# Moving two small ScalarE operations ahead of exponentials, and a small VectorE pair ahead of a copy, in a fused four-layer kernel

## What was changed

On ScalarE, the copy of group G's second values goes ahead of unit 0's two groups of exponentials. On ScalarE again, the exponential that makes the weights `en` goes ahead of the last unit's exponentials of `CT` (`combined(7)`). On VectorE, the two operations that make that exponential's input (a minimum and a difference) go ahead of the copy of the last unit's spread sums. No operation is added, dropped or changed.

```diff
                 copy_states(second_group)
+                copy_second_values(second_group)
                 slot_sums(0, 0)
                 slot_sums(0, 1)
-                copy_second_values(second_group)
                 for u in range(UNITS):
                     dispatch(u)
 ...
                         copy_sums(u)
                         for j in range(2):
                             slot_sums(u + 1, j)
+                    else:
+                        act.wait_ge(s["en0"], 1)
+                        nc.scalar.activation(en[:, :], en[:, :], ACT.Exp).then_inc(s["en"], 1)
                     combined(u)
                     if u == 0:
                         norm.shift(act, nc, X, XN, 1).then_inc(s["xn1"], 1)
-                act.wait_ge(s["en0"], 1)
-                nc.scalar.activation(en[:, :], en[:, :], ACT.Exp).then_inc(s["en"], 1)
 ...
-                copy_last_sums()
                 dve.wait_ge(s["mt"], UNITS)
                 v.tensor_tensor(mt[:, :], by_half(nmn)[:, :, 0], by_half(nmn)[:, :, 1], ALU.min).then_inc(s["mt"], 1)
                 dve.wait_ge(s["mt"], UNITS + 1)
                 v.tensor_tensor(by_half(en), mt[:, :].unsqueeze(2).to_broadcast([P, 2 * NSEQ, 2]), by_half(nmn), ALU.subtract).then_inc(s["en0"], 1)
+                copy_last_sums()
                 copy_slots(UNITS - 1)
```

## The computation

```python
x = x + attn0(layernorm(x)); x = x + dense_mixture(layernorm(x))
x = x + delta_rule(layernorm(x))           # "second values" belong here: the second half of each sequence
# fourth layer
logits = einsum('bnd,esd->bnes', xn, se)   # xn: normalised tokens, se: normalised slot embeddings
dispatch = softmax(logits, axis=1)         # over the tokens: "slot sums" are its denominators
combine = softmax(logits.reshape(B, N, -1), axis=-1)   # over all slots, in two halves with a maximum each
slots = einsum('bnd,bnes->besd', xn, dispatch)
gate = gelu(einsum('besd,edf->besf', slots, Wg) + bg)
up = einsum('besd,edf->besf', slots, Wu) + bu
eout = einsum('besf,efo->beso', gate * up, Wd) + bd
x = x + einsum('bns,bso->bno', combine, eout)
```

## The kernel as it stood

| what | value |
|---|---|
| median of 3 runs | 389.48 us (373.01, 389.48, 395.99) |
| the profiled execution's own time | 374.55 us |
| its span (slowest core, core 2) | 372.8 us; the cores 370.2 to 372.8 us |
| granted TensorE clock, mean of a core | 0.991 to 0.998 |
| TensorE matmul busy | 349.5 us (94%) |
| VectorE, ScalarE, GpSimd busy | 258.5, 226.0, 184.9 us |
| chain that ended last | PE 61%, DVE 15%, ACT 5%, issue 4%, POOL 2% of the span |

### Profiler output for the unedited kernel

One profiled execution on the slowest core, in us unless ns is written; L12 is line 12 of the kernel. 1 busy time (PEld: TensorE's weight loads), 2 busy tenths in 40 slices (PEclk: granted clock), 3 DMA queues, 4 the chain that ended last, 5 costly groups with the idle time before them and its releaser, 6 DMA issues.

```text
span 372.8 us, 6108 instructions; the slowest of 8 cores (370.2 to 372.8 us)
## 1 busy us (share of the span) xinstructions
PE 349.5 (94%) x2067; PEld 275.5 (74%) x2067; DVE 258.5 (69%) x617; ACT 226.0 (61%) x466; POOL 184.9 (50%) x223
## 2 busy tenths in 40 slices
PE   6999898999999999999999889989899999999994
PEld 2534476767687777878788779977667786999993
DVE  6656689999978556477675686655677786745655
ACT  3778979567779665697754380113496867535321
POOL 2001456467777677767785306401346665744401
PEclk9899999999999999999999999999999999999998
DMA  6791084000000000000000199100020000000002
GB/s 161 177 268 46 2 267 135 2 0 1 2 2 2 0 0 2 1 1 2 0 0 2 30 309 294 47 0 3 16 99 2 1 2 0 4 0 2 2 0 58
DMA packets 18942, 18.07 MB, mean 48 GB/s; under 512 B 2720, under 2 KB 15360, under 8 KB 18784
## 3 DMA queue, kind: packets, MB, share of 16 engines
q1 hardware_dynamic: 18768, 17.62, 16.5%
q10 hardware_dynamic: 144, 0.07, 0.1%
HBM read 17.15 MB, written 0.52 MB: 47 GB/s over the span
## 4 chain that ended last, share of the span: by engine, by line
PE 61%; DVE 15%; ACT 5%; issue 4%; POOL 2%; POOLq 0%; DVEq 0%; ACTq 0%
PE bank L132 7%; PE bank L134 7%; PE bank L133 7%; PE bank L2048 4%; PE bank L2064 4%; PE bank L1935 3%; PE bank L1748 3%; PE bank L1044 2%; PE bank L1046 2%; PE bank L1045 2%; DVE m_hs L1356 2%; PE bank L1856 2%; PE bank L1759 2%; PE bank L1858 1%; PE bank L1857 1%
## 5 line engine op out<-in xcount | busy, mean ns | idle before, releaser
L1221 POOL TENSOR_TENSOR m_hT_low<-m_hs,m_hT_high 128x512 fp32r<-128x512 f32 x63 | 85.3, 1358 | 42.0 <-ACT m_hT_high L1148 41.9
L1356 DVE TENSOR_TENSOR m_hs<-m_hs,bank 128x512 f32<-128x512 f32 x64 | 43.5, 682 | 34.9 <-ACT m_hs L1142 23.2
L1148 ACT CAST m_hT_high<-m_hs 128x512 fp32r<-128x512 f32 x64 | 39.5, 618 | 16.2 <-DVE m_hs L1356 16.2
L1142 ACT ACTIVATE m_hs<-bank 128x512 f32<-128x512 f32 x64 | 38.3, 598 | 11.1 <-PE bank L134 10.9
L2210 ACT ACTIVATE second_work<-bank,kept_bg 128x256 f32<-128x256 f32 x32 | 13.3, 470 | 25.6 <-PE bank L134 25.6
L2486 DVE SCALAR_TENSOR_TENSOR second_work<-bank,kept_bu,second_work 128x256 f32<-128x256 f32 x32 | 13.9, 479 | 17.3 <-ACT second_work L2210 17.2
L1044 PE MATMUL bank<-m_hT_high,down_high 128*128 128x512 f32 x60 | 23.9, 399 | 0.2 <-DVE stage L1364 0.2
L1045 PE MATMUL bank<-m_hT_low,down_high 128*128 128x512 f32 x60 | 23.6, 393 | 0.0
L1046 PE MATMUL bank<-m_hT_high,down_low 128*128 128x512 f32 x60 | 23.5, 392 | 0.0
L2048 PE MATMUL bank<-wd,second_work 128*128 128x128 f32 x128 | 17.1, 276 | 1.0 <-DVE second_work L2486 1.0
L1171 ACT COPY spread<-bank 128x512 f32<-128x512 f32 x16 | 9.4, 587 | 13.9 <-PE bank L998 13.8
(11 more groups left out here) (562 smaller groups left out, 1093.3 us busy)
## 6 DMA issues: line engine op xcount, KB each, us to landing
stage<-in_w_gate_dram SPq DMA_DIRECT2D x8, 256.0 KB, 4.6
stage<-in_w_up_dram SPq DMA_DIRECT2D x8, 256.0 KB, 5.2
stage<-in_w_down_dram SPq DMA_DIRECT2D x8, 256.0 KB, 6.8
wg<-in_Wg_dram SPq DMA_DIRECT2D x1, 2048.0 KB, 11.9
wu<-in_Wu_dram SPq DMA_DIRECT2D x1, 2048.0 KB, 18.3
second_work<-in_bd_dram SPq DMA_DIRECT2D x1, 1024.0 KB, 4.9
const<-in_const_dram SPq DMA_DIRECT2D x1, 704.0 KB, 6.9
se<-in_slots_dram SPq DMA_DIRECT2D x1, 512.0 KB, 8.7
```

Source lines behind the costliest of these rows:

```text
L1142: nc.scalar.activation(hs[m % DEPTH][:, :], gate_bank[m % 2][:, :], ACT.Silu).then_inc(s["silu"], 1)
L1148: nc.scalar.copy(hT[m % DEPTH][0][:, :], hu[m % DEPTH]).then_inc(s["hh"], 1)
L1221: nc.gpsimd.tensor_tensor(hT[m % DEPTH][1][:, :], hu[m % DEPTH], hT[m % DEPTH][0][:, :].bitcast(F32), ALU.subtract).then_inc(s["h"], 1)
L1356: v.tensor_tensor(hu[m % DEPTH], hs[m % DEPTH][:, :], up_bank[m % 2][:, :], ALU.mult).then_inc(s["hu"], 1)
```

## A guess before measuring

TensorE was taken to bound the kernel, the change paying only where it waits: 1.2 + 0.3 = 1.5 us (0.4%) off 373.01 gives 371.5 us, range 369.5 to 388.0, its upper part for the spread of the times before.

## Measured

Run time stayed within half a per cent, down by 0.41%.

| what | before | after |
|---|---|---|
| median of 20 runs | 374.22 us (372.94 to 395.99) | 372.86 us (371.50 to 387.78) |
| ratio after to before | | 0.9959, 95% interval 0.9947 to 0.9971 |
| span of the profiled execution, slowest core | 372.8 us | 370.3 us |
| median span of the 8 cores | 370.9 us | 369.35 us |

The kernel became faster by 0.41%, that is 1.5 us of 374.2 (by the interval 1.1 to 2.0).

What follows compares the result with a forecast made beforehand.

Steps and rivals of the forecast that it cites:

- The copy costs the exponentials nothing: Ahead of unit 0's exponentials, the copy takes 0.39 us, ends as they are released at 260.88, and delays them about 0.05.
- 1.2 us gained at the second values: TensorE's 1.23 us idle for ScalarE's copy goes; through VectorE's chain and GpSimd's root nearly all reaches the end.
- 0.3 us at the last sums: ScalarE's 0.22 us exponential leaves the stretch before the table load; VectorE's 0.76 us idle has room for the pair.
- The danger seen in a 0.55 us operation on 8 columns: At the last sums, L2449 seemed to wait for GpSimd; moved to about 312.3, the pair should pass before L1694 at 312.99.
- The level of the time: Whole kernel: 373.01 us, the lowest of three times before, less 1.5 us gives 371.5 us.
- being caught: The pair's second operation waits behind GpSimd's L1694 until 314.25; table load 1.1 us late; with half the first gain lost, 373.5 us.

## Looking back

### Why the prediction was right

**The main cause.** The kernel became 0.41% faster (ratio 0.9959, 0.9947 to 0.9971) chiefly because TensorE no longer idles 1.23 us for ScalarE's copy of the second values. The copy's input had been ready 2.2 us before the copy ran, behind four exponentials that were not urgent. With this copy alone moved ahead of them, the stretch from group G's products with its states to unit 0's first gathering product took 12.04 to 12.06 us on every core instead of 13.34, and the time fell by 0.28% (0.12 to 0.44). With the copy between the two groups of exponentials TensorE idled 0.32 us and the stretch was 12.44.

**The copy costs the exponentials nothing: right.** The forecast was that the copy would end just where VectorE's maxima release the exponentials, and delay them by 0.05 us. In the trace after, the maxima start at 259.29 and the exponentials at 260.01, 0.72 us later; before it was 0.71 (260.17 and 260.88). ScalarE had idled 2.62 us ahead of the exponentials; now it idles 2.27 us ahead of the copy, and the copy fills the rest.

**1.2 us gained at the second values: right, 1.29 measured.** The forecast took TensorE's idle time as the gain and let nearly all of it reach the end. TensorE no longer idles there, and what the stretch gained stayed: from unit 0's gathering product to unit 7's token shifts it is 39.27 us before and after. The path did change, which the forecast didn't say. VectorE's mask behind TensorE's second scores now starts 2.21 us after the maxima (259.29 to 261.50), where it was 3.71 (260.17 to 263.88): 1.50 us sooner, of which 1.29 remain. In between, TensorE now idles 0.23 us for GpSimd's split of the maxima, 0.8 us after the second scores start; that is about the size of what is missing, but no run took that wait away. That 1.29 came so close to the idle time is thus in part luck.

**0.3 us at the last sums: the size right at 0.31, its make-up wrong.** The prediction put it down to the 0.22 us exponential leaving the stretch ahead of the table load, and gave the earlier pair no size of its own. That step failed. With VectorE's pair moved ahead and the exponential left in place, 0.21 of the 0.31 us were there; the exponential's own move gave 0.10. ScalarE starts a small operation before the one ahead of it has ended when its input is ready: 0.11 us before, in that run, so that it held the table load up by 0.13 us. The Trainium skill, page "ScalarE: Activation LUTs", has it that activations back to back overlap by about 93 ns; the trace agrees within 0.02. So an operation's own duration overstates what taking it away saves.

**The danger seen in a 0.55 us operation on 8 columns: read rightly, escaped by hundredths of a us.** The prediction read from the trace before that this minimum ended with GpSimd's subtraction (314.28 and 314.25) and so had waited for it, and forecast that in its new place the pair would pass before the next subtraction. On seven cores the minimum took 0.15 us, just ahead of GpSimd's cast, and the difference behind it stood 0.47 to 0.48 us until the cast had ended, which on core 2 was 0.06 us before the subtraction began (310.81 and 310.87). That the cast would hold one of the two the forecast didn't say. On core 0 the cast started 0.13 us ahead of the minimum, and it was the minimum that stood, 0.53 us:

```profile
308.46 0.64 POOL L1692 CAST l_slots_high<-l_slots_now 128x512 fp32r<-128x512 f32 x1 [1.11 <-DVE l_slots_now L2366]
...
308.59 0.53 DVE L2449 TENSOR_TENSOR l_mt<-l_nmn 128x8 f32<-128x8 f32 x1
...
309.15 0.18 DVE L2451 TENSOR_TENSOR l_en<-l_mt,l_nmn 128x16 f32<-128x16 f32 x1
309.18 1.28 POOL L1694 TENSOR_TENSOR spread_parts<-l_slots_now,l_slots_high 128x512 fp32r<-128x512 f32 x1
```

There the difference started 0.03 us before GpSimd's subtraction of 1.28 us, took its usual 0.18 and ended after the subtraction had begun, so on that core the forecast that both pass before it did not hold. That the difference wasn't held there is luck: on core 2 of the same execution a cast on 6 columns (L2346) started 0.02 us before a GpSimd operation of 0.72 us (L1702) and stood 0.77; on core 0 it had the same lead and took 0.17. With the pair made to wait until GpSimd's subtraction had begun, the minimum stood 1.15 us, the stretch from unit 7's token shifts to the first product down was 8.37 us instead of 7.08, and the ratio to the kernel before was 1.0013 (0.9996 to 1.0029). The prediction had put being caught at 1.4 us (1.1 late instead of 0.3 early); it is 1.29.

The Trainium skill names a cause for this. Its page "SBUF — State Buffer", under "Who interferes with whom", says that GpSimd's only SBUF ports are VectorE's second pair, locked for a whole instruction, and that a VectorE instruction with two SBUF inputs contends with a GpSimd instruction that reads SBUF. The trace agrees: both operations of the pair read two SBUF inputs and stood until the cast or the subtraction ended, while the copy of the last sums, which reads PSUM, took 0.69 us beside the subtraction and 0.68 in the run with the held pair, where it started after the subtraction (at 310.36 behind 310.21). One SBUF input is no protection either: the cast that stood 0.77 us has only one.

**The level of the time: missed by 1.4 us.** The forecast took 1.5 us from 373.01, the lowest of three times, and gave 371.5. The median measured is 372.86 and the lowest of 20 runs 371.50. The step that failed is the starting value: over 20 runs the kernel before has a median of 374.22 and a lowest time of 372.94, so 373.01 was near its floor and not its usual time. The difference of 1.5 us came out, within 1.1 to 2.0. The stated range of 369.5 to 388.0 also holds the 374.22 of the unchanged kernel, so that the time lay in it says little; the stretches are what bears the forecast out.

### What to carry to other kernels

On an engine that works its list in order, look for a short operation that another engine waits for and whose input was ready long before it ran; compare its input's end with its start, and check that the engine idled in between. What that gave here was about the waiting engine's idle time (1.23 us of idle, 1.29 gained), not the 2.15 us by which the copy moved; behind it the next wait showed at once. Before putting small VectorE operations on SBUF operands into a gap, see what GpSimd does then: an operation of 0.15 us can stand for nearly the whole of GpSimd's 1.27 us (it stood 1.15).

### What the runs showed of the hardware that was not expected

- An activation of 0.22 us cost 0.13 us at the end of a run of activations when its input was ready, since it started 0.11 us before its predecessor ended; with its input late it cost 0.33.
- VectorE's operations stood for a GpSimd cast of 0.61 us as they did for its subtraction of 1.27 us, and which of the pair stood differed between cores of one execution: the second for 0.47 us where the first had started 0.01 to 0.03 us ahead of the cast, the first for 0.53 us where it started 0.13 us behind it. A start 0.02 us ahead of GpSimd's was no safe margin: a cast on 6 columns stood 0.77 us on one core after such a start and took 0.17 on another.
- After a TensorE wait of 1.70 us one core of eight fell to the 1.2 GHz level (granted clock 0.50 over 2 us) and lost 1.06 us more; seven did not.
